# Twenty-two matmuls whose result nobody reads, ahead of five of TensorE's waits

### Which function is being tuned?

```python
h = patches(x) @ W_tok.T + b                      # 16x16 patches of 3x224x224
h = LN(h + state_space_scan(h))                   # in_proj, 4-tap conv, silu, scan over 16 states, LN, gate, out_proj
h = LN(h + r_k_mix(h))                            # sigmoid(xr Wr) * (relu(xk Wk)**2 Wv)
h = LN(h + gamma * attention(h))                  # 8 heads, leaky scores, softmax
h = LN(h + top2_of_8_experts(h))
```

### What does the change do?

Two helpers are added. `keep_busy(n)` issues n matmuls of the identity with 196 columns of a weight tile into columns 256 to 451 of YB, without starting a sum. `keep_busy_in(o, n)` does the same into a whole bank. Five calls are placed in TensorE's stream: 5 matmuls in slot 5 ahead of `AV1`, 4 in slot 8 ahead of the `h2T` transposes, 6 in slot 9 ahead of xb (in the bank of `qk`, after `free("qk", s)`), 4 in slot 12 ahead of the first scores, and 3 in slot 13 ahead of the first pair of experts. Nothing reads what they write.

```diff
--- before.py
+++ after.py
@@ -133,6 +133,7 @@
 LAST = IMAGES - 1 + AT_STORE // GROUPS
 
 CYCLE = 4
+WARM_AV, WARM_H2T, WARM_XB, WARM_SCORES, WARM_PAIR = 5, 4, 6, 4, 3
 
 
 G0_USES = {"k": AT_RK, "patch0": AT_PATCH[0], "v": AT_V, "moeT": AT_MOE_T, "AV2": AT_AV[2], "qk": AT_QK, "h3T2": AT_H3T2, "values": AT_VALUES}
@@ -526,6 +527,16 @@
                 after(pe, bank.drained, bank.count(name, s) - 1)
                 return bank.tile
 
+            def keep_busy(n):
+
+                for _ in range(n):
+                    mm(YB[0:TB, BLK * P:BLK * P + T], lhsT=idn[:, 0:TB], rhs=win[:, 0, 0:T], start=False, stop=False,
+                       skip_group_check=True)
+
+            def keep_busy_in(o, n):
+                for _ in range(n):
+                    mm(o[:, 0:T], lhsT=idn[:], rhs=win[:, 0, 0:T], start=True, stop=True)
+
             def patches(s, part):
 
                 o = free(f"patch{part}", s)
@@ -738,6 +749,8 @@
                     for s, q in at(AT_H3T):
                         pe.wait_ge(normed["att"], s + 1)
                         turn(s, "h3T", h3)
+                    for s, q in at(13):
+                        keep_busy(WARM_PAIR)
                     for p in range(PAIRS):
                         for s, q in at(AT_PAIR[p]):
                             expert_pair(s, p)
@@ -746,6 +759,10 @@
                     for part in range(3):
                         for s, q in at(AT_PATCH[part]):
                             patches(s, part)
+                    for s, q in at(5):
+                        keep_busy(WARM_AV)
+                    for s, q in at(12):
+                        keep_busy(WARM_SCORES)
                     for n in range(UNITS):
                         for s, q in at(AT_SCORES[n]):
                             scores(s, n)
@@ -760,6 +777,8 @@
                             sum_states(s, q, k)
                     for s, q in at(AT_Z):
                         project_in(s, hT[q], "z", IC)
+                    for s, q in at(AT_QK - 1):
+                        keep_busy_in(free("qk", s), WARM_XB)
                     for s, q in at(AT_XB):
                         pe.wait_ge(where["embed"].drained, where["embed"].count("embed", s))
                         project_in(s, hT[q], "xb", 0)
@@ -772,6 +791,8 @@
                     for s, q in at(AT_H1T):
                         pe.wait_ge(where["out"].drained, where["out"].count("out", s))
                         turn(s, "h1T", h1)
+                    for s, q in at(8):
+                        keep_busy(WARM_H2T)
                     for s, q in at(AT_H2T):
                         pe.wait_ge(normed["ffn"], s + 1)
                         turn(s, "h2T", h2[q % 2])
```

### Where does the old version spend its time?

One profiled execution on the slowest core, in us unless ns is written; L12 is line 12 of the kernel. 1 busy time (PEld: TensorE's weight loads), 2 busy tenths in 40 slices (PEclk: granted clock), 3 DMA queues, 4 the chain that ended last, 5 costly groups with the idle time before them and its releaser, 6 DMA issues.

```text
span 5627.5 us, 92000 instructions
## 1 busy us (share of the span) xinstructions
PE 4786.2 (85%) x31488; PEld 4177.9 (74%) x31488; DVE 3742.6 (67%) x7504; ACT 3935.9 (70%) x9282; POOL 4455.1 (79%) x3336
## 2 busy tenths in 40 slices
PE   4788888888888888888888888888888888888897
PEld 4677777777777777777777777777777777777776
DVE  3666666667667667667666666666676676676663
ACT  4777677677677777676676676776777776766752
POOL 5988878888788788788788788887887887887860
PEclk7899999999999989999999999999999999999987
DMA  4222222222222222222222222222222222222110
GB/s 108 57 46 60 66 54 59 66 54 57 68 49 60 68 51 60 59 61 60 53 66 60 54 59 67 54 57 68 50 60 69 49 60 65 54 60 54 56 38 24
DMA packets 730610, 328.77 MB, mean 58 GB/s; under 512 B 631543, under 2 KB 655393, under 8 KB 729889
## 3 DMA queue, kind: packets, MB, share of 16 engines
q1 hardware_dynamic: 730144, 322.89, 23.4%
HBM read 307.88 MB, written 14.90 MB: 57 GB/s over the span
## 4 chain that ended last, share of the span: by engine, by line
PE 33%; DVE 31%; ACT 23%; issue 9%; POOL 3%; SPq 1%; DVEq 0%; DMA 0%; ACTq 0%; POOLq 0%
DVE X L1063 13%; PE G L699 7%; PE SB L556 6%; ACT dA L867 5%; PE YB L579 4%; PE G L600 4%; DVE nmx L1110 3%; PE SB L658 3%; PE G L619 2%; PE G L671 2%; ACT dt L851 2%; ACT soft L851 2%; DVE hg L1179 2%; ACT y L882 2%; ACT pr L931 2%
## 5 line engine op out<-in xcount | busy, mean ns | idle before, releaser
L1063 DVE TENSOR_TENSOR_SCAN X<-dA,X 128x392 f32<-128x392 f32 x2048 | 1875.8, 958 | 1216.8 <-ACT dA L867 1181.7
L474 POOL TENSOR_TENSOR X<-X,Cb 128x784 f32<-128x784 f32 x1024 | 1893.4, 1849 | 4.6 <-DVE X L1063 4.6
L464 POOL TENSOR_TENSOR X<-u,Bb 128x784 f32<-128x784 f32 x1024 | 1894.9, 1850 | 2.1 <-DMA Bb<-proj_rows 2.1
L867 ACT ACTIVATE dA<-dt,negA 128x195 f32<-128x195 f32 x4096 | 1523.5, 418 | 287.4 <-DVE X L1063 249.1
L579 PE MATMUL YB<-idn,X 128*98 128x128 f32 x8192 | 1145.9, 288 | 29.0 <-POOL X L474 29.0
L579 PEld LDWEIGHTS YB<-idn,X 128*98 128x98 f32 x8192 | 974.9, 136 | 126.0 <-POOL X L474 105.3
L699 PE MATMUL G<-hg,we 128*128 128x196 f32 x4096 | 726.6, 334 | 79.0 <-DVE hg L1179 78.8
L699 PEld LDWEIGHTS G<-hg,we 128*128 128x128 f32 x4096 | 683.5, 192 | 89.9 <-issue 87.3
L556 PE MATMUL SB<-hT,win 128*128 128x196 f32 x2048 | 536.2, 435 | 183.2 <-ACT pT L946 164.6
L556 PEld LDWEIGHTS SB<-hT,win 128*128 128x128 f32 x2048 | 487.3, 259 | 213.2 <-ACT hT L808 191.4
L671 PE MATMUL G<-vs,pT 98*98 98x33 f32 x4096 | 419.4, 259 | 130.5 <-DVE att L1127 113.0
(11 more groups left out here) (147 smaller groups left out, 7284.5 us busy)
## 6 DMA issues: line engine op xcount, KB each, us to landing
Bb<-proj_rows SPq DMA_DIRECT2D x256, 392.0 KB, 4.5
Cb<-proj_rows SPq DMA_DIRECT2D x256, 392.0 KB, 3.8
Gb<-gate_rows SPq DMA_DIRECT2D x64, 784.0 KB, 4.6
px<-in_x SPq DMA_DIRECT2D x1024, 36.8 KB
out<-ob SPq DMA_DIRECT2D x64, 196.0 KB
dtin<-proj_rows SPq DMA_DIRECT2D x64, 98.0 KB, 2.8
we<-in_w_e SPq DMA_DIRECT2D x1, 2048.0 KB
proj_rows<-pj SPq DMA_DIRECT2D x64, 25.3 KB
```

What stands on the lines that cost most here:

```text
L464: tt(X[(GROUPS * s + g) % RING][:], u[q % 2][:, c:c + 1, :].broadcast_to([P, NG, T]), Bb[:, NG * ng:NG * (ng + 1), :], ALU.mult).then_inc( ...
L474: tt(t[:], t[:], Cb[:, n0:n0 + NG, :], ALU.mult).then_inc(prod_ready, 1)
L867: last = go(dA[i % DRING][:, j, 1:T], dt_[q % 2][:, c, 1:T], ACT.Exp, scale=negA[:, c, n:n + 1])
L1063: v.tensor_tensor_scan(t, dA[i % DRING].rearrange("p n t -> p (n t)"), t, 0.0, ALU.mult, ALU.add).then_inc(scan_done, 1)
```

### What were the times without the change?

| | |
|---|---|
| median of three runs | 5629.7 us (5628.28 to 5631.26) |
| profiled execution, its span | 5629.32 us, 5627.5 us |
| busy share of the span: TensorE, GpSimd, ScalarE, VectorE | 85%, 79%, 70%, 67% |
| chain that ended last: TensorE, VectorE, ScalarE, issue, GpSimd | 33%, 31%, 23%, 9%, 3% |
| granted TensorE clock, mean of the span | 0.909 |
| granted clock, 3013.4 to 3015.9 us / 3015.9 to 3022.1 us | 1.00 / 0.59 |
| granted clock, 3038.2 to 3045.7 us / 3055 to 3087 us | 0.59 / 1.00 |

### What happened to the run time?

The kernel needs nearly the same time, 0.23% less.

The changed kernel took 5615.87 us, median of eight runs (5604.98 to 5625.28), against 5629.03 us before: a ratio of 0.9977, 95% interval 0.9966 to 0.9988. It is faster by 13 us, or 0.2 us an image, where 51 us were forecast. Its profiled execution took 5617.82 us, with a span of 5616.0 us.

What follows compares the result with a forecast made beforehand. TensorE at low clock was taken to be on the chain that ends last: -2.1 us ahead of AV1 and +1.3 at xb make -0.8 us an image, over 64 images -51 us, so 5575 us; range 5430 to 5690 us.

Steps and rivals of the forecast that it cites:

- the price of the six: Ahead of xb: six at low clock take 2.1 us, xb starts 2.5 us late, 1.2 gained back; net loss 1.3 us.
- all that is behind them: Behind the six: some six xb matmuls and the output projection gain about 1.2 us as the clock rises.
- The gain ahead of AV1: Five matmuls in the wait hold the clock; 2.1 us an image saved, nearly all on the chain.
- three TensorE pieces: After the 1.86 us wait: two transpose rounds and a state sum, 1.51, 1.71, 1.32 us, fall to about 0.81, 0.89, 0.7.
- the five fit: Ahead of AV1: five matmuls at 0.18 us each fill 0.9 of the 1.86 us wait and delay nothing.
- The bank that was not empty: Ahead of xb: the six need VectorE to have drained the AV2 result, 0.46 us after xb could start.
- The four, four and three save nothing of their own: At the smaller waits: these added matmuls fit but save nothing of their own, since the clock was full there.
- The way to a better time: At xb: if the six also keep the clock up, xb ends earlier, gaining 1 to 3 us more an image, towards 5430.

### Why was the prediction wrong in size?

The main cause of the measured outcome: the six matmuls ahead of the xb projection take back nearly all that the other sixteen bring. They may start only when VectorE has drained the attention result that holds their bank, and xb stands behind them on the chain that ends last. With the six and their wait taken out the kernel took 5467.4 us, against 5615.9 with them and 5629 before; with the six alone added to the kernel before it took 5738.9.

- **The direction was right.** A gain at `AV1`, a loss at xb and a small net gain were forecast, 5575 us; measured were 5615.9 us. The net of 0.8 us an image was 0.2.
- **The main step that failed is the price of the six: a net loss of 1.3 us an image, 83 us, was forecast.** Taken out of the changed kernel with their wait they give back 148 us, 2.3 us an image; added alone to the kernel before they cost 109 us, 1.7 an image. The other sixteen bring 162 us without the six and 123 with them, where 134 were forecast; so either way the six are the larger miss, and with the 148 in place of the 83 the gain shrinks to 13 us. The price of one matmul was taken as 2.92 / 16 = 0.18 us, but the sixteen rows of a projection are eight matmuls: each fp32 matmul of 196 columns leaves two records. One costs 2.92 / 8 = 0.365 us at full clock. The six were put at 2.1 us and are busy for 3.37 us an image on average. On the other side xb takes 1.48 us less behind the six than behind the wait alone, where 1.2 us had been allowed for all that is behind them.
- **That the loss looks right where it was forecast is luck.** From VectorE's drain of `AV2` to the statistics of `out` the changed kernel takes 1.36 us longer than the kernel before (10.69 against 9.33 us), next to the forecast 1.3. But this is the net of two things: the six with their wait lengthen the stretch by 2.68 us, and the other sixteen alone shorten it by 1.32 us, to 8.01. No gain of the sixteen was forecast there. It comes as the clock falls at another moment and spares part of xb, which without the six often takes 4.5 us instead of 5.56; why the fall moved isn't shown.
- **The gain ahead of AV1 was put too high: 2.1 us an image forecast, 1.63 measured.** The forecast took the shortening of three TensorE pieces as a shortening of the chain. The first, a round of transposes, did shrink from 1.51 to 0.87 us, but then ScalarE became the bound: copying that round out (0.82 us), four decay operations (1.06 us) and a norm (1.08 us) now lead to the next link, and the state sum and the second round are no longer on the chain. The time from the end of `zs`, VectorE's step ahead of these pieces, to the drain of `AV2` fell from 21.04 to 19.41 us. Time that one engine saves on a chain counts only until the next engine's own queue of work ends last. That the five fit was right, but with little room: they take 1.82 us of a 1.86 us wait, not 0.9, and leave 0.20 us of waiting behind them.
- **The bank that was not empty was read rightly.** VectorE's drain of `AV2` was forecast to hold the six until 0.46 us after xb could start; TensorE's wait there grew from 2.74 to 3.26 us. The wait alone, without the six, made the kernel 48 us slower (5515.7 against 5467.4 us).
- **"The four, four and three save nothing of their own" was wrong.** With the six and these eleven gone, only the five left, the kernel took 5533.1 us, 66 us more than with the eleven in place (5467.4 us). The clock had been full at those waits in the kernel before, but with the five alone it fell at the first experts in nearly every second image, whose 16 matmuls then took 8.08 us at a granted clock of 0.68 instead of 5.54 at 1.00.
- **The way to a better time was a matter of place.** The same six in spare columns of the sum bank, ahead of that slot's state sum, wait for nothing and end before xb may start: 5402.0 us, xb 2.89 us, the granted clock 1.00 from 1000 to 5000 us.

The trace has 0.365 us for one fp32 matmul of 196 columns at full clock. The Trainium skill, in "FP8 and Floating Point Precision", section "TensorE Precision Notes", says that true FP32 takes four passes through the array. With four passes of one column a cycle one matmul would cost 4 x 196 / 2.4 GHz = 0.33 us, an estimate that takes the passes from that page; the trace agrees within 0.04 us, and both speak against 0.18.

With all 22 added matmuls in idle time the granted clock was 1.00 from 1000 to 5000 us, against 0.92 before over the same stretch: matmuls whose result nobody reads keep the clock up too. The Trainium skill, in "TensorE: Matmul & The Clock Gate", Part 1, says that the throttled state is the default and that activity releases it. The runs agree.

### What carries over to other kernels?

Filler work that keeps TensorE's clock up is worth its place and nothing else: it must be free to start when the wait begins and must end before the awaited event, so follow the release of the bank that it writes, not only the length of the wait. Here six matmuls behind a bank's release cost 148 us, and the same six in idle time saved 65 (5467.4 to 5402.0 us). Price one filler matmul by a known number of matmuls in the program, not by the records of a row. When a change moves the period, look again at every wait where the clock had been full: the first experts ran at full clock in the kernel before, at 85.3 us an image, and at 0.68 in nearly every second image with five matmuls added ahead of `AV1`, at 83.8 us.

### What did the runs show of the hardware that was not expected?

- In the trace of the kernel before, the clock fell behind a wait of 1.86 us before `AV1` (granted clock 0.59 from 3015.9 to 3022.1 us) and stayed full behind one of 1.99 us before the scores (1.00 from 3055 to 3087 us). The length of a wait alone doesn't tell whether the clock falls.
```profile
3054.98 0.90 PE L648 MATMUL SB<-km,qm 32*98 32x392 f32 x4 [1.99 <-DVE xbs L1048]
```
- With the five alone the period alternated between about 82.4 and 84.9 us, and the first experts between 5.54 and 8.08 us, with the same work for each image. In the changed kernel, too, xb and the six took different times from image to image (six: 2.26 to 4.29 us). The changed kernel also has a wider spread between executions: 5604.98 to 5625.28 us in eight runs, against 5628.01 to 5631.26 before. That the one causes the other isn't shown.
